# Token stores to expert slots: at most three in flight, on three semaphores

**Profile.** How to read it: one execution, slowest core, us unless ns; L and a number is a source line. 1 busy time by engine, 2 the same in 40 slices (tenths; PEclk the granted TensorE clock), 3 DMA queues, 4 the chain that set the end, 5 groups by cost and what they waited for, 6 DMA issues and landing times. The chain is left out here.

```text
span 562.9 us, 7187 instructions
## 1 busy us (share of the span) xinstructions
PE 466.9 (83%) x1969; PEld 312.4 (56%) x1970; DVE 248.6 (44%) x753; ACT 124.6 (22%) x346; POOL 208.7 (37%) x164
## 2 busy tenths in 40 slices
PE   5979992799999999208978869799999999999910
PEld 3646561466666666104658766465666666666600
DVE  5471211245445445263486473712144545445425
ACT  3301110122222222105483242011022222222200
POOL 0037740165565655300000000577215565655620
PEclk9989996799999999756989876799999999999965
DMA  8999789166666656550000000133216666656556
GB/s 288 343 361 367 230 303 358 59 117 98 109 107 100 114 100 90 109 151 0 0 1 2 1 1 0 62 111 111 71 28 109 106 110 101 112 100 101 95 109 218
DMA packets 53687, 69.64 MB, mean 124 GB/s; under 512 B 5691, under 2 KB 49851, under 8 KB 52923
## 3 DMA queue, kind: packets, MB, share of 16 engines
q1 hardware_dynamic: 37043, 47.82, 26.8%
q0 software_dynamic: 16608, 21.37, 23.8%
HBM read 33.04 MB, written 36.13 MB: 123 GB/s over the span
## 5 line engine op out<-in xcount | busy, mean ns | idle before, releaser
L659 POOL DMA_INDIRECT sums<-ar,idx x94 | 145.2, 1545 | 151.2 <-DVE ar L814 128.4
L339 PE MATMUL ps<-W,ar 128*128 x376 | 132.6, 475 | 1.2 <-ACT ar L536 0.6
L648 POOL DMA_INDIRECT slots<-XR,pos x64 | 62.9, 982 | 179.6 <-DVE pos L775 125.5
L357 PE MATMUL ps<-W,ar 88*128 x376 | 97.0, 380 | 1.5 <-DVE ar L807 1.5
L801 DVE SCALAR_TENSOR_TENSOR ar<-ps,xs,ar 128x176 f32<-128x176 f32 x94 | 37.7, 401 | 107.0 <-ACT ar L541 107.0
L339 PEld LDWEIGHTS ps<-W,ar 128*128 128x128 f32 x376 | 64.2, 190 | 25.8 <-issue 2.6
L541 ACT ACTIVATE ar<-ps 128x176 f32<-128x176 f32 x94 | 29.9, 318 | 188.8 <-PE ps L339 188.8
L357 PEld LDWEIGHTS ps<-W,ar 88*128 88x128 f32 x376 | 64.0, 190 | 7.5 <-issue 2.0
L314 PE MATMUL ps<-WS,ar 128*128 128x256 f32 (+1 forms) x192 | 48.6, 398 | 7.6 <-DVE ar L716 7.6
L814 DVE COPY ar<-ps 128x256 f32<-128x256 f32 x94 | 39.9, 425 | 24.5 <-PE ps L357 24.4
L294 PE MATMUL ps<-XT,WS 128*128 128x512 f32 x96 | 50.5, 652 | 0.0
(11 more groups left out here) (127 smaller groups left out, 401.9 us busy)
## 6 DMA issues: line engine op xcount, KB each, us to landing
xs<-slots SPq DMA_DIRECT2D x94, 138.0 KB, 2.5
sums<-zeros SPq DMA_DIRECT2D x6, 1152.0 KB, 25.5
slots<-zeros SPq DMA_DIRECT2D x1, 6486.0 KB, 30.2
back<-sums SPq DMA_DIRECT2D x48, 128.0 KB, 2.2
W<-w SPq DMA_DIRECT2D x4, 1408.0 KB
W<-w SPq DMA_DIRECT2D x1, 2816.0 KB
sums<-ar,idx POOLq DMA_INDIRECT x94, 3.8
WS<-wsh SPq DMA_DIRECT2D x1, 1408.0 KB, 8.1
```

The lines of the kernel that those rows point to most:

```text
L339: mm = pe.matmul(ps[:, 4 + i % 2, 0:2 * FE], xt[i % 2][:, k * P:(k + 1) * P], w, start=k == 0, stop=k == KD - 1)
L357: mm = pe.matmul(ps[:, 2 + i % 2, 0:D], ht[i % 2][:, c * P:(c + 1) * P], w, start=c == 0, stop=c == 1)
L648: pool.indirect_dma_start(out=slots_dram[:, :], out_offset=bass.IndirectOffsetOnAxis(ap=pos[:, t, r:r + 1], axis=0), in_=XR[:, t, :], in_o ...
L659: pool.indirect_dma_start(out=sums_dram[f][a][:, :], out_offset=bass.IndirectOffsetOnAxis(ap=idx[:, i:i + 1], axis=0), in_=ys[i % NY], in_ ...
```

**Timings so far.**

| what | value |
|---|---|
| median of three runs | 563.01 us (562.23 to 565.64) |
| the profiled execution, own time | 564.69 us |
| its span, first to last instruction | 562.9 us |
| TensorE busy | 466.9 us (83%) |
| VectorE busy | 248.6 us (44%) |
| GpSimd busy | 208.7 us (37%) |
| 64 indirect stores to slots, GpSimd busy | 62.9 us, 982 ns each |
| DMA traffic | 69.64 MB, mean 124 GB/s |
| mean granted TensorE clock, share of full speed | 0.906 |

**Computes.**

```python
x = x + 0.5 * ffn(layernorm(x), gate_w, sgate_w, w13, w2, shared_gate_up_w, shared_down_w)
x = x + attention(layernorm(x), Wq, Wk, Wv, Wo, norm_w)
x = x + 0.5 * ffn(layernorm(x), gate_w, sgate_w, w13, w2, shared_gate_up_w, shared_down_w)

def ffn(x, ...):
    shared = (silu(g) * u) @ shared_down_w.T * sigmoid(x @ sgate_w.T)   # g, u: halves of x @ shared_gate_up_w.T
    topk_w, topk_ids = top_k(softmax(x @ gate_w.T), 4)
    for w13_e, w2_e, e in experts:                                     # 16 of them
        coef = sum(where(topk_ids == e, topk_w, 0))
        acc = acc + (silu_and_mul(x @ w13_e.T) @ w2_e.T) * coef
    return shared + acc
```

**Change tried.** Instead of one semaphore that counts all 32 stores of a pass, there are three that take turns. Before store i is issued, GpSimd waits until the store three before it, on the same semaphore, has landed; this also holds from one pass to the next. SyncE waits for all three semaphores before it loads slot tiles.

```diff
+NS = 3
 
 NJ = 6
 LAST = FS - (NJ - 1) * P
@@ -171,8 +173,9 @@
             sem(n) for n in "s_cst s_wg s_ws s_we s_wa s_fill s_zero s_out".split())
         s_set, s_ids = sem("s_set"), sem("s_ids")
         s_mv, s_ln, s_rs, s_xn, s_tp, s_xc = (sem(n) for n in "s_mv s_ln s_rs s_xn s_tp s_xc".split())
-        s_lg, s_lgc, s_ex, s_sgx, s_sel, s_rank, s_pos, s_disp, s_tab, s_chain = (
-            sem(n) for n in "s_lg s_lgc s_ex s_sgx s_sel s_rank s_pos s_disp s_tab s_chain".split())
+        s_lg, s_lgc, s_ex, s_sgx, s_sel, s_rank, s_pos, s_tab, s_chain = (
+            sem(n) for n in "s_lg s_lgc s_ex s_sgx s_sel s_rank s_pos s_tab s_chain".split())
+        s_disp = [sem(f"s_disp{a}") for a in range(NS)]
         s_ug, s_uu, s_usi, s_uh, s_u2, s_xsh = (sem(n) for n in "s_ug s_uu s_usi s_uh s_u2 s_xsh".split())
         s_xs = [sem(f"s_xs{i}") for i in range(NX)]
         s_tx, s_xtc, s_l1, s_sil, s_hm, s_ht, s_htc, s_l2, s_y = (
@@ -215,6 +218,10 @@
         def turns_of(a):
 
             return len(range(a, TL, NA))
+
+        def stores_of(a):
+
+            return len(range(a, NT * TOPK, NS))
 
         @block.sync
         def _(sp):
@@ -240,7 +247,8 @@
             sp.dma_start(nw[:, :], normw).then_inc(s_wa, 16)
 
             for f in range(2):
-                sp.wait_ge(s_disp, 16 * NT * TOPK * (f + 1))
+                for a in range(NS):
+                    sp.wait_ge(s_disp[a], 16 * stores_of(a) * (f + 1))
                 for i in range(TL):
 
                     wait(sp, s_hm, TL * f + i - NX + 1)
@@ -645,9 +653,12 @@
                 pool.wait_ge(s_pos, f + 1)
                 for t in range(NT):
                     for r in range(TOPK):
+                        i = t * TOPK + r
+
+                        wait(pool, s_disp[i % NS], 16 * (stores_of(i % NS) * f + i // NS))
                         pool.indirect_dma_start(
                             out=slots_dram[:, :], out_offset=bass.IndirectOffsetOnAxis(ap=pos[:, t, r:r + 1], axis=0),
-                            in_=XR[:, t, :], in_offset=None).then_inc(s_disp, 16)
+                            in_=XR[:, t, :], in_offset=None).then_inc(s_disp[i % NS], 16)
 
             def gather_sums(f):
                 pool.wait_ge(s_zero, 32 * NA)
```

**Outcome.** New time over old: 1.0232, so slower.

| | before | after |
|---|---|---|
| median of 10 runs each, same chip | 565.54 us | 578.51 us |
| ratio after / before | | 1.0232, 95% interval 1.0191 to 1.0273 |
| the profiled execution, own time | 564.69 us | 580.40 us |
| its span | 562.9 us | 578.5 us |
| first tile of slots on VectorE, first pass | 101.28 us | 114.61 us |

What follows compares the result with a forecast made beforehand. First-pass slots wait for DMA: the bulk ends near 88 us instead of 95, but late stores put the first tile at 105.7, 4.4 us later than 101.28. No change that matters: 567 us expected, from 558 to 577.

Steps and rivals of the forecast that it cites:

- Second pass: Second pass: stores land in 2.5 us, three in flight allow one per 0.94 us, under today's 1.27; nothing changes.
- SyncE's own gain: First pass, SyncE's queue: the bulk gets more of the DMA engines and ends near 88 us instead of 95.
- the 3.4 us of unused engine time: First pass, 64 to 78 us: DMA engines 0.76 busy, leaving 3.4 us from which the bulk's earlier end was estimated.
- the first four stores landed in 6.8 us beside the bulk, so the pace falls to 2.37 us: First pass, beside the bulk: with three in flight, one store per (6.8+0.31)/3 = 2.37 us.
- by then 22 stores are out: First pass: 22 stores, counted from the first at 36.4 us, are issued when the bulk ends near 88 us.
- the sum: First pass, after the bulk: ten more stores at 1.27 us reach 100.7, landing 103.2; first tile's load ends at 105.7.
- predicted end pace: First pass, stores behind the bulk: one issued every 1.27 us.
- the prediction's rule: GpSimd's stores: landing time plus 0.31 us idle before an issue, divided by three in flight, gives the time per store.
- The loss that was named: First pass: landings stay at 9.7 us, first tile near 115 us, kernel 576 us; slower by over 1% given 0.38.
- its pace of 3.34 us: First pass, the loss case: landings of 9.7 us beside the bulk give 3.34 us per store, 15 out by 88 us.
- its free stretch: First pass, the loss case: from 88 us the 17 stores left take 21.6 us.

**Why the prediction was wrong.**

What was predicted: nothing in the second pass; in the first pass the stores fall behind the bulk, the bulk ends earlier, and the two nearly cancel, 567 us within 558 to 577. Measured were 578.51 us, against 565.54 before. The direction of both effects was right, but the pace of the stores was wrong where it mattered: one landing time was taken for the whole stretch.

- **The main cause.** With three in flight a store is issued only when the one three before it has landed. Beside the bulk of the first pass (weight loads and zero fills in SyncE's queue) stores landed in 5 to 20 us, not in the 2.5 us that they take alone, so that GpSimd sat idle 38.7 us; the last of the 32 stores was issued at 109.84 us instead of 76.64, and the first load of a slot tile, which waits for all of them, brought its tile at 114.61 us instead of 101.28. That is 13.3 us, and the median grew by 13.0. With the limit taken out of the first pass alone the kernel took 565.57 us, against 565.19 before.
- **Second pass, right.** A landing takes 2.5 us there, three in flight allow more than GpSimd's pace of one per 1.27 us, and no store waited.
- **SyncE's own gain, right.** The bulk was predicted to be issued by 88 us; it was by 88.85, where before it held the first slot load until 95.44. The gain of 6.6 us was worth nothing, since the queue that ended last was then GpSimd's. The figure was partly luck: the 3.4 us of unused engine time that it was estimated from lead from 95 only to about 92 us. The bulk gained from 68 to 84 us, where it moved 4.70 MB instead of 2.12, while from 52 to 68 us the stores' unused share went to nobody; and 13 of the 32 stores were left behind the bulk.
- **The step that failed: "the first four stores landed in 6.8 us beside the bulk, so the pace falls to 2.37 us", and "by then 22 stores are out".** The landing of the first four, from 36 to 42 us, was taken for the whole stretch. As a median it even held: 6.8 us over the 16 stores issued from 34 to 84 us. But while W2, the load of the experts' second weights, was under way, it was 15.9 us (median of the three stores issued from 44 to 52 us, which now had at most two others beside them), and a pace adds up every wait, not the median. The six stores from 43.44 to 69.65 us took 26.2 us instead of 6 x 2.37 = 14.2, which is 12.0 us lost; the nine behind them came at 2.13 us each, a little faster than predicted. The 22nd store went out at 97.19 us, not at 88: 9.2 us late. From the first, at 36.24, that is one per (97.19 - 36.24)/21 = 2.90 us, as from a landing of 3 x 2.90 - 0.31 = 8.4 us. From there on the sum held: ten more at 1.27 us, 109.84.
- **A smaller slip inside that step.** The end of the bulk's issue was taken for the end of its traffic. At 88.83 us 19 stores were out instead of 22, which by the predicted end pace is 3 x 1.27 = 3.8 us. But the next three still took until 97.19, 8.4 us instead of 3.8, because bulk that had been issued was still landing: SyncE's queue took 81.3% of the DMA engines from 84 to 92 us, and the store issued at 93.90 had first waited 4.11 us for an earlier one.
- **Is depth all there is to it?** With eight in flight the kernel took 567.46 us. With W2 loaded in sixteen transfers instead of one a store landed in 6.1 us, and three in flight gave one per (85.46 - 36.45)/23 = 2.13 us up to the 24th, just (6.1 + 0.31)/3; that cost 9.8 us against the same kernel without a limit (570.23 to 560.47), and five in flight cost nothing (560.80). Beside W2 in small pieces the prediction's rule, landing time over number in flight, held. Beside W2 in one piece landing is no fixed number: with eight in flight the stores issued from 44 to 52 us took 21.2 us instead of 15.9, and from 55 to 68 us stores landed 5 to 7 us apart with three and with eight alike. Why W2 in one piece holds the stores up is not settled; the runs show that loading the same bytes in sixteen transfers ends it.
- **The loss that was named** (first tile near 115 us, 576 us) came close to the measured 114.61 us, by two errors against each other: its pace of 3.34 us was slower than the measured 2.90, and its free stretch began at 88 us instead of 97.

Two places of the Trainium skill bear on this. Its page "DMA: Bandwidth & Descriptors", section "Queues, rings and completion order", says that a DMA engine takes turns between the queues that it has work for and drains a whole packet from one before it goes on. The runs are compatible with that: stores issued from 44 to 52 us landed in 15.9 us with W2 in runs of 32 KB and in 6.1 us with W2 in runs of 2 KB. They do not show that the turns are the cause, and the profile's packets need not be the page's. The same page's section "Why a DMA increments its semaphore by 16 and not by 1" says that a copy from SyncE's queue is spread over the largest number of engines, up to 16, that divides the slowest dimension of both its sides, and that a transfer's semaphore is complete only when all its engines have counted. By that rule, as an estimate, W2 on 88 partitions lies on 11 of 16 engines, 0.69, whether split or not. The trace is compatible: from 60 to 68 us SyncE's queue took 53.0% of the engines before the change and 52.8% after it, and by the packet records at most 12 of W2's 32 KB packets were under way at once, mostly 10 or 11 from 52 to 64 us. No record tells one engine from another, and for the split W2 this is not shown.

**What to carry to other kernels.**

A limit of n in flight allows n stores per landing time. Take the landing time stretch by stretch, the worst one too, not from the first few, a median over all, or a stretch where they run alone, and compare (landing + issue gap)/n with the issuer's own pace: by that, with a gap of 0.31 us and a pace of 1.27 us, 6.1 us want five in flight (measured: no loss), and 2.5 us three. The comparison needs a landing that stays the same with depth. It did beside W2 in sixteen transfers (6.1 us with three and with five in flight, 5.7 without a limit); beside W2 in one piece it did not (15.9 us with three, 21.2 with eight), so no depth can be worked out from it there; eight cost some 2 us. A queue without a limit can be the cheaper one where the reader waits for the last store only and nothing needs the buffers back. Taking a small transfer out of the way of a bulk one pays only until the small one is the last to end: write down both ends.

**What the runs showed of the hardware.**

How long a store took to land followed the kind of traffic beside it more than its own bytes: 2.5 us alone, 6.9 us beside the weight loads ahead of W2, 6.1 us beside W2 in 2 KB runs, 15.9 us beside W2 in 32 KB runs. Fewer stores in flight did not make them land faster beside the long runs: of those issued from 44 to 52 us, the unlimited kernel's seven landed in a median of 11.6 us (13.8 with the limit in the second pass alone), the seven of the kernel with eight in flight in 21.2, and the limited kernel's three in 15.9. Each is one profiled execution. By the packet records a 32 KB packet of W2 took 2.16 us (median) in the changed kernel, an 11 KB packet of the weights ahead of it 0.42: three times the bytes, five times the time.

Throttling one queue gave its share to the other in one stretch and not in another. From 52 to 68 us, beside W2, the stores' share of the engines fell from 18.6 to 9.0%, and that of the bulk stayed at 69.4 and 67.9%; from 68 to 76 us, behind W2, the stores' fell from 59.8 to 16.7% and the bulk's rose from 20.8 to 76.2%. An explanation for the first is that the bulk then lay on some of the engines and the others had only stores to do, with too few in flight to keep them busy; that fits the shares and the 10 or 11 packets of W2 under way at once, but no run here shows it engine by engine.

Loading W2 in sixteen pieces instead of one, with the same bytes, made the kernel before 0.95% faster: 560.47 against 565.19 us. The DMA share from 60 to 68 us rose from 0.72 to 0.96, and the first slot load was issued at 88.69 us instead of 95.44. In these 8 us 1.04 MB of the bulk moved with W2 in one piece, and 1.86 MB with W2 in sixteen. Whether it is the shorter packets or the number of transfers that fills the engines was not tried.
